# Group norm scale kept out of the stored spectrum and applied at the pole sums and by GpSimd, row statistics between the transforms

### Which function is being tuned?

```python
# layer 0
x = x + conv3x3(gn(x), per-sample weights)        # attention over 4 kernels
# layer 1: Laplace neural operator on v = gn(x), 8 groups of 2 channels
alpha = fft2(v)
A, Bm = 1/(omega1 - pole1), 1/(omega2 - pole2)
S  = einsum('ikpq,oikp,xikq->oxik', residue, A, Bm)
r1 = einsum('biox,oixk->bkox', alpha, S)          # mixes channels per wave number
C  = einsum('biox,oikp->bikpx', alpha, A)         # pole sums
r2 = einsum('bikpx,xikq->bikpq', C, Bm) * residue
x  = x + ifft2(r1).real + (poles of r2 in time) / Nx / Ny

def gn(v):                                        # per sample and group
    return (v - mean) / sqrt(var + 1e-5)
```

### What was edited?

The coefficients are stored without the factor 1/std: ScalarE scales every `wave_y` result by one constant and leaves out the column of wave number zero, which TensorE makes anew from a corrected copy (`column`) once the mean is known. 1/std is applied to the `pole_y` results. The row statistics stand after each group's `wave_x` fold, the sum over partitions after the last one, and `pole_y` and `pole_x` run three steps later in `ORDER`. In the mixing stage GpSimd multiplies each half block by 1/std into a buffer `V` of its own (`normal`), in the order in which `high` and `low` then read it; the block in `D` stays as loaded, and `finish` adds to that. `normal` of a half block starts two half blocks earlier than `raw` did.

```diff
-LAG_Y, LAG_E, LAG_M = 4, 6, 7
-SUM_AT = 2
+LAG_Y, LAG_E, LAG_M = 4, 9, 10
+SUM_AT = NG
...
+        if k == LAG_E:
+            order.append(("column", 0, 0))
...
+                sp.wait_ge(col_ok, n + 1)
...
-                def take_mean(g):
-
-                    dve.wait_ge(z_sum, NG * n + g + 1)
-                    z0 = Z[:, 0, 2 * g:2 * g + 2, 0]
-                    dve.tensor_tensor(z0, z0, sm[:, 4, g:g + 1].broadcast_to([P, 2]), ALU.add).then_inc(z_fixed, 1)
-
...
-                lk(rows_stats(Y, 1, range(NG)))
+                for g in range(NG):
+                    wave_x(g)
+                    rows_stats(Y, 1, (g,)).then_inc(rows_done, 1)
+                dve.wait_ge(rows_done, NG * n + NG)
...
-                wave_x(0)
...
-                wave_x(1)
-                wave_x(2)
 
                 dve.wait_ge(stat_sum, n + 1)
-                lk(dve.tensor_copy(sm[:, 1], psS[:, 0:NG]))
-                lk(dve.tensor_tensor(sm[:, 2], sm[:, 1], sm[:, 1], ALU.mult))
-                lk(dve.tensor_tensor(sm[:, 3], psS[:, NG:2 * NG], sm[:, 2], ALU.subtract))
+                lk(dve.tensor_copy(sm[:, 1:3].rearrange("p a g -> p (a g)"), psS[:, 0:2 * NG]))
+                lk(dve.tensor_scalar(sm[:, 4], sm[:, 1], -2.0 * W, None, ALU.mult))
+                dve.wait_ge(z_sum, NG * n + NG)
+                dve.tensor_tensor(zc[:].rearrange("p (g i) -> p g i", g=NG), Z[:, 0, :, 0].rearrange("p (g i) -> p g i", g=NG),
+                                  sm[:, 4].rearrange("p (g o) -> p g o", o=1).broadcast_to([P, NG, 2]), ALU.add).then_inc(z_fixed, 1)
+                lk(dve.tensor_tensor(sm[:, 0], sm[:, 1], sm[:, 1], ALU.mult))
+                lk(dve.tensor_tensor(sm[:, 3], sm[:, 2], sm[:, 0], ALU.subtract))
...
+                dve.wait_ge(col_filled, n + 1)
+                dve.tensor_scalar(Cv(s)[:, 0, :, 0], psS[:, 32:32 + C], back, None, ALU.mult).then_inc(col_ok, 1)
...
-                take_mean(0)
-                wave_x(3)
-                take_mean(1)
...
-                for g in range(4, NG):
-                    take_mean(g - 2)
-                    wave_x(g)
-                take_mean(NG - 2)
-                take_mean(NG - 1)
...
+                    elif kind == "column":
+                        pe.wait_ge(z_fixed, n + 1)
+                        pe.matmul(psS[:, 32:32 + C], dft_y[:, 0], zc[:], start=True, stop=True).then_inc(col_filled, 1)
                     elif kind == "pole_y":
                         f = FILL[kind, g, h]
+                        if g == 0:
+                            pe.wait_ge(col_ok, n + 1)
...
-                        if (g, h) == (0, 0):
+                        if (g, h) == (NG - 3, 0):
                             act.wait_ge(var_ok, n + 1)
                             act.activation(sm[:, 5], sm[:, 3], ACT.Sqrt).then_inc(rooted, 1)
-                            act.wait_ge(scale_ok, n + 1)
+                        if h == 0:
+                            act.wait_ge(rows_done, NG * n + g + 1)
+                    elif g == 0:
+                        act.wait_ge(scale_ok, n + 1)
+                    act.wait_ge(c_filled, FILLS * n + f + 1)
+                    pair = psC[:, f % 2].rearrange("p (i k) -> p i k", i=2)
+                    if kind == "pole_y":
+                        act.activation(Eb[:, g % 2].rearrange("p i t m -> p (i t m)"), psC[:, f % 2], ACT.Identity, scale=r2[:, g:g + 1]).then_inc(c_emptied, 1)
                     else:
-                        dst = Eb[:, g % 2].rearrange("p i t m -> p (i t m)")
-                    act.wait_ge(c_filled, FILLS * n + f + 1)
-                    if kind == "wave_y":
-                        act.activation(dst, psC[:, f % 2], ACT.Identity, scale=r2[:, g:g + 1]).then_inc(c_emptied, 1)
-                    else:
-                        act.activation(dst, psC[:, f % 2], ACT.Identity).then_inc(c_emptied, 1)
+                        a = 1 - h
+                        act.activation(Cc[:, h, 2 * g:2 * g + 2, a:], pair[:, :, a:], ACT.Identity, scale=keep["scale"][:, 1:2]).then_inc(c_emptied, 1)
...
-                dve.tensor_tensor(pairs(hl[:, 1, 1]), spectrum(g, s, u, x), pairs(hl[:, 0, 1]), ALU.subtract).then_inc(h_low, 1)
+                dve.tensor_tensor(plane(hl[:, 1, 1]), V[x][:], plane(hl[:, 0, 1]), ALU.subtract).then_inc(h_low, 1)
...
-                dve.wait_ge(raw_ok, 2 * U + f // 2 + 1)
                 dve.wait_ge(mixed, 4 + 4 * U + f + 1)
...
+                act.wait_ge(v_ok, X + 1)
                 act.wait_ge(mixed, 4 * (NU * g + u) + 2 * x + 2)
-                act.activation(pairs(high_low[x][:, 0, 1]), spectrum(g, s, u, x), ACT.Identity).then_inc(h_high, 1)
+                act.activation(plane(high_low[x][:, 0, 1]), V[x][:], ACT.Identity).then_inc(h_high, 1)
...
-            def raw(g, s, u, x):
-
-                pool.wait_ge(s_spread, 4 + 2 * (NU * g + u) + x + 1)
-                v = half_block(g, s, u, x)
-                pool.tensor_tensor(v, v, stdp[:].rearrange("p (n o) -> p n o", o=1).broadcast_to([P, B, 32]), ALU.mult).then_inc(raw_ok, 1)
+            def normal(g, s, u, x):
+
+                if u % 2 == 0 and x == 0:
+                    pool.wait_ge(d_in[2 * s + u // 2], loaded(g, s))
+                pool.wait_ge(s_spread, 2 * (NU * g + u) + x + 3)
+                by = rstd[:].rearrange("p (a n b) -> p a n b", a=1, b=1).broadcast_to([P, 16, B, 2])
+                pool.tensor_tensor(V[x][:].rearrange("p (k n e) -> p k n e", n=B, e=2), spectrum(g, s, u, x), by, ALU.mult).then_inc(v_ok, 1)
```

More of the change, by code:

```diff
@@ L555, in wave_phase @@
         sm = sb("sm", [P, 8, NG])
-        r2 = sb("r2", [P, NG])
+        r2, zc = sb("r2", [P, NG]), sb("zc", [P, C])
         psV = ctx.enter_context(nc.psum_tensor("psV", [P, 2, 2, 512], F32))
@@ L569, in wave_phase @@
         own, mean_ok = sem("own1"), sem("mean_ok")
+        rows_done, col_filled, col_ok = sem("rows_done"), sem("col_filled"), sem("col_ok")
         part_stats, stat_sum, var_ok, rooted, scale_ok, z_fixed = (sem(s) for s in ("part_stats", "stat_sum", "var_ok", "rooted1", "scale_ok", "z_fixed"))
@@ L731, in body @@
                         dve.wait_ge(rr_stored, 16 * n + 16)
-                        dve.tensor_scalar(rr[:], psS[:, P:2 * P], 0.5 / (PIX * H_SCALE), None, ALU.mult).then_inc(rr_ok, 1)
+                        dve.tensor_scalar(rr[:], psS[:, P:2 * P], 0.5 / PIX, None, ALU.mult).then_inc(rr_ok, 1)
                 dve.wait_ge(v_emptied, PAIRS * n + 2 + NGR)
-                lk(rows_stats(Y, 1, range(NG)))
+                for g in range(NG):
+                    wave_x(g)
+                    rows_stats(Y, 1, (g,)).then_inc(rows_done, 1)
+                dve.wait_ge(rows_done, NG * n + NG)
                 sv = st[:].rearrange("p g h q (e v) -> p (g h) (q e) v", e=2)
@@ L754, in body @@
                 dve.tensor_scalar(sm[:, 3], sm[:, 3], EPS, None, ALU.add).then_inc(var_ok, 1)
-                lk(dve.tensor_scalar(sm[:, 4], sm[:, 1], -2.0 * W, None, ALU.mult))
+                dve.wait_ge(col_filled, n + 1)
+                dve.tensor_scalar(Cv(s)[:, 0, :, 0], psS[:, 32:32 + C], back, None, ALU.mult).then_inc(col_ok, 1)
                 lk(dve.tensor_scalar(sm[:, 7], sm[:, 1], back, None, ALU.mult))
@@ L766, in body @@
                 lk(dve.tensor_scalar(sm[:, 6], sm[:, 6], 0.5, None, ALU.mult))
-                lk(dve.reciprocal(r2[:], sm[:, 6]))
-                dve.tensor_scalar(r2[:], r2[:], back, H_SCALE, ALU.mult, ALU.mult).then_inc(scale_ok, 1)
+                dve.reciprocal(r2[:], sm[:, 6]).then_inc(scale_ok, 1)
                 dve.tensor_copy(keep["std2"][:, bass.ds(n, 1), :], sm[:, 6:7])
-                for g in range(4, NG):
-                    take_mean(g - 2)
-                    wave_x(g)
-                take_mean(NG - 2)
-                take_mean(NG - 1)
                 if not last:
@@ L879, in body @@
                         if h == 0:
-                            pe.wait_ge(z_fixed, NG * n + g + 1)
+                            pe.wait_ge(z_sum, NG * n + g + 1)
                         else:
@@ L960, in body @@
                     if kind == "wave_y":
-                        dst = Cc[:, h, 2 * g:2 * g + 2].rearrange("p i k -> p (i k)")
-                        if (g, h) == (0, 0):
+                        if (g, h) == (NG - 3, 0):
                             act.wait_ge(var_ok, n + 1)
                             act.activation(sm[:, 5], sm[:, 3], ACT.Sqrt).then_inc(rooted, 1)
-                            act.wait_ge(scale_ok, n + 1)
-                    else:
-                        dst = Eb[:, g % 2].rearrange("p i t m -> p (i t m)")
-                    act.wait_ge(c_filled, FILLS * n + f + 1)
-                    if kind == "wave_y":
-                        act.activation(dst, psC[:, f % 2], ACT.Identity, scale=r2[:, g:g + 1]).then_inc(c_emptied, 1)
-                    else:
-                        act.activation(dst, psC[:, f % 2], ACT.Identity).then_inc(c_emptied, 1)
+                        if h == 0:
```

(31 more changed lines are left out.)

### What did one profiled run look like?

How to read it: one execution, slowest core, us unless ns; L and a number is a source line. 1 busy time by engine, 2 the same in 40 slices (tenths; PEclk the granted TensorE clock), 3 DMA queues, 4 the chain that set the end, 5 groups by cost and what they waited for, 6 DMA issues and landing times. The chain is left out here.

```text
span 7525.7 us, 203616 instructions
## 1 busy us (share of the span) xinstructions
PE 5901.9 (78%) x84432; PEld 5164.2 (69%) x84432; DVE 5113.5 (68%) x8970; ACT 3415.1 (45%) x4761; POOL 1735.6 (23%) x675
## 2 busy tenths in 40 slices
PE   0018888888888888888924778778778599999999
PEld 0017777777777777777823666667667488888888
DVE  8945665555655556665689999899999555555555
ACT  0015444445444445444413777667667233333333
POOL 4712212222212222212102444444444000000000
PEclk9989999999999999999967999999999799999999
DMA  8745555554555555555402443343443466566654
GB/s 353 315 100 97 89 104 102 99 98 85 100 100 105 97 104 91 91 103 103 84 24 83 156 159 144 152 159 139 156 159 137 116 174 169 164 173 174 174 168 142
DMA packets 925164, 1004.60 MB, mean 133 GB/s; under 512 B 65070, under 2 KB 903342, under 8 KB 903470
## 3 DMA queue, kind: packets, MB, share of 16 engines
q1 hardware_dynamic: 924334, 992.40, 50.1%
HBM read 587.44 MB, written 404.82 MB: 132 GB/s over the span
## 5 line engine op out<-in xcount | busy, mean ns | idle before, releaser
L856 PE MATMUL psV<-ws,X 128*128 128x96 f16 x24768 | 1113.5, 210 | 235.3 <-issue 127.1
L815 POOL TENSOR_TENSOR X<-raw_x,X 128x2048 f16<-128x2048 f32 x192 | 690.4, 3596 | 2551.9 <-ACT raw_x L934 2551.9
L856 PEld LDWEIGHTS psV<-ws,X 128*128 128x128 f16 x24768 | 1104.6, 100 | 242.9 <-issue 133.3
L1482 PEld LDWEIGHTS psX<-HL,SB 128*128 128x128 f16 x24384 | 791.4, 100 | 352.0 <-issue 313.3
L1482 PE MATMUL psX<-HL,SB 128*128 128x64 f16 x24384 | 816.8, 196 | 247.5 <-DVE SB L1302 204.3
L946 ACT ACTIVATE halves<-psV 128x480 f32<-128x480 f32 (+2 forms) x544 | 312.2, 574 | 1324.6 <-PE psV L856 843.1
L721 DVE TENSOR_TENSOR U<-psV,halves 128x480 f32<-128x480 f32 (+1 forms) x576 | 503.1, 961 | 398.3 <-ACT halves L946 398.3
L1416 POOL TENSOR_TENSOR D<-D,stdp 128x1024 f32<-128x1024 f32 x256 | 493.0, 1926 | 975.0 <-DVE SB L1302 975.0
L871 PE MATMUL psV<-const,U 128*128 128x128 f32 x4096 | 568.3, 301 | 157.2 <-DVE U L694 96.2
L871 PEld LDWEIGHTS psV<-const,U 128*128 128x128 f32 x4096 | 545.8, 215 | 200.3 <-DVE U L694 108.2
L1693 PEld LDWEIGHTS psB<-inv,Zr 128*128 128x128 f32 x4096 | 618.1, 191 | 52.6
(11 more groups left out here) (280 smaller groups left out, 9523.3 us busy)
## 6 DMA issues: line engine op xcount, KB each, us to landing
raw_x<-in_x SPq DMA_DIRECT2D x1248, 128.0 KB, 5.1
x_in<-in_x SPq DMA_DIRECT2D x32, 4096.0 KB, 12.7
coef<-U SPq DMA_DIRECT2D x128, 1024.0 KB, 8.8
D<-coef SPq DMA_DIRECT2D x64, 2048.0 KB, 12.8
coef<-D SPq DMA_DIRECT2D x64, 2048.0 KB, 7.7
G<-coef SPq DMA_DIRECT2D x128, 1024.0 KB, 10.7
out<-O SPq DMA_DIRECT2D x128, 1024.0 KB, 4.5
raw_x<-in_x SPq DMA_DIRECT2D x160, 48.0 KB, 1.8
```

The lines of the kernel that those rows point to most:

```text
L815: pool.tensor_tensor(Xs[1][:, j0:j1, 1:W + 1], raw_x[:, c % 2, 0:j1 - j0], Xs[0][:, j0:j1, 1:W + 1], ALU.subtract).then_inc(normed, 1)
L856: mm = pe.matmul(out[:, (j - j0) * NO:(j - j0 + 1) * NO], Xs[xr][:, j, h * P + dx:h * P + dx + P], ws[wr][:, dx], start=(t + dx == 0), sto ...
L1482: mm = pe.matmul(acc[:, :, b], S[:, p, 2 * (HEADS * (f % 2) + b) + q], column(moving[r][q], b), start=(q + t == 0), stop=(q + t == 3))
```

### What were the times without the change?

| what | value |
|---|---|
| time, median of 3 runs | 7514.86 us (7511.99 to 7546.8) |
| the profiled execution's own time, and its span | 7527.53 us, 7525.7 us |
| wave stage, 370 to 3800 us: busy TensorE, VectorE, ScalarE, GpSimd | 2861.59, 2002.26, 1553.33, 700.29 us of 3430 |
| mixing stage, 4000 to 5900 us: the same | 1435.69, 1735.71, 1301.86, 827.05 us of 1900 |
| inverse stage, 5900 to 7526 us: the same | 1588.78, 847.01, 548.62, 0.00 us of 1626 |
| TensorE's granted clock in these three, as a share of full speed | 0.95, 0.91, 0.99 |

### Did it help?

The edit cost 1.3% of the run time.

The changed kernel takes 7621.34 us (median of 3 runs, 7621.01 to 7633.36) against 7514.86 us: 1.0134 times as long, with a 95% interval of 1.0089 to 1.0178. Its profiled execution has a span of 7619.1 us, 93.4 more than before. The stages show where these lie. From the start to the last product of the wave stage it takes 3880.8 us instead of 3810.1, 70.8 more; from there to the first product of the mixing stage 7.8 more; from there to the first product of the inverse transform (L1681 before) 14.8 more; the rest is the same.

What follows compares the result with a forecast made beforehand. TensorE was taken as nearly full in the wave stage, VectorE as full in mixing. 7514.9 us minus 48 (1.5 us in 32 samples), mixing unchanged, gave 7467 us, with 7385 to 7580 holding it 8 times in 10.

Steps and rivals of the forecast that it cites:

- The old gaps go: Wave stage: TensorE's waits per sample of 3.0 us for the first x fold and 1.6 us for scaled coefficients both go.
- the prediction's new terms: Wave stage: new TensorE gaps, about 3 us ahead of the sum over partitions and about 2 us ahead of first `pole_y`.
- About 3 us ahead of the sum: Wave stage: copy 0.6, fold 1.3, last statistics 0.57, chained operations some 1.8 us, partly covered by `wave_y`, leave about 3 us.
- the prediction's 1.5 us won per sample: Wave stage: net gain counted from 1 to 3 us less per sample; over 32 samples, 48 us less.
- 2.33 us case: Wave stage: a small VectorE operation sat behind a GpSimd one for 2.33 us; such waits may lose part of the gain.
- About 2 us ahead of the first pole sum: Wave stage: the root stands between ScalarE's 2.1 us norms, and its lateness holds the first `pole_y` by about 2 us.
- The mixing stage stays: Mixing stage: VectorE is full, `normal` takes 1.91 us like `raw`, `low` and `high` gain nothing; stage time unchanged.
- the way to the slower side: Mixing stage: GpSimd's paired walk takes 2.5 us, `low` ends 0.6 us later, 151 us more; slower by over 0.5%: 0.24.

### Why was the prediction wrong?

**The main cause.** The loss lies in the wave stage, 70.8 of 93.4 us. The change puts the sum over partitions and the root of the variance where other engines' work for the next sample stands in the way. First, a VectorE operation of the statistics on 8 elements waits for a GpSimd subtraction of 3.94 us and lasts 3.90 us instead of 0.17, in 31 of 32 samples, so TensorE idles 7.36 us ahead of the sum. Second, the root stands in ScalarE's order behind a norm of the next sample's input, so the first pole sum comes 1.9 us late; and that norm's input comes by DMA some 10 us after its buffer is free, which holds the root as soon as the sum comes earlier. Freeing the statistics from the subtraction and covering them with one more product pair left the kernel at 7588 us; moving the last four norms behind the root alone left it at 7565; all three together gave 7402 us, 1.7% less than before the change. The new order itself is thus not slow; its two waits are, and each hides part of what the other's removal gives: of the time before, the first two remedies win some 0.5% (not clear of noise), the norms alone 0.8%, all three 3.0%. Whether the remedies would help the kernel before as well wasn't tried.

**The old gaps go: right for most.** The wait of 3.0 us a sample for the first x fold fell to 0.3 us. The gaps behind ScalarE's copies of the pole sums fell from 1.7 us to 0.2. Ahead of the first pole sum, where TensorE had waited 1.6 us, it still waits 1.9, as the prediction's new terms had it.

**About 3 us ahead of the sum: the step that failed, a mis-sized term.** The prediction added up the last fold, the last statistics and a chain of small operations. The gap measured 7.36 us. The plain chain was sized well: with the subtraction held away the gap was 3.63 us. The other 3.7 us are the 8-element operation behind GpSimd. With 7.36 us in place of about 3, the prediction's 1.5 us won per sample become some 2.9 lost; the wave stage lost 2.2 (70.8 us in 32 samples). The prediction had seen a 2.33 us case of this and allowed for "part" of the gain, without asking where the next subtraction would fall: the norm that releases it ended at 2075.66 us, 0.14 us before the operation began. The Trainium skill, "SBUF — State Buffer", section "Who interferes with whom", says that whichever of VectorE and GpSimd issues first gets the shared port pair for the whole instruction and the other blocks, and that a VectorE instruction with at most one SBUF input, outside the two-port modes, is free of it. The traces agree: the blocked operation ended 0.02 us after GpSimd's, and inside another subtraction a similar small operation that read PSUM took 0.24 us, while the next one, from SBUF to SBUF, took 3.44. By that rule these two blocked operations, with one SBUF input each, would have been in a two-port mode, which no run here shows.

**About 2 us ahead of the first pole sum, because the root stands between ScalarE's norms: right, in size (1.9 us) and mechanism.** In the sample looked at, the norm ahead of the root took 2.09 us and started without a wait, its input having landed at least 1.1 us earlier; with the last four norms moved behind the root alone, the gap fell to 0.5 us. What the hand count left out is the load close behind. Once the sum came earlier, ScalarE waited for that norm's DMA: with the subtraction held away alone the gap rose to 3.5 us, and with the sum one pair later as well to 7.3 us (ScalarE's wait was 5.7 us in one sample). That is why taking away the 3.7 us won only 36 us in the wave stage. Before the change ScalarE waited for the same load too, 41.0 us in 20 samples, but the root stood ahead of all these norms, so only a copy of a pole sum came late, the gap of 1.7 us above.

**Left out: the clock.** Behind the long gap TensorE runs at half its full clock (0.50 granted); in the sample looked at, four products and the first pole sum took 6.38 and 3.57 us instead of 3.76 and 2.05, 4.1 us in all. The gaps of before cost clock too (0.66 granted just behind the wait for the first x fold), so only the difference counts, and it wasn't measured by itself.

**The mixing stage stays: wrong in the operation, nearly right in the time.** GpSimd took 2.17 us instead of the 1.91 assumed, since it reads the block in pairs of elements; `low` ended 1.09 us after it as before, and so 0.25 us later. That is the way to the slower side that the prediction named, at under half its size. Over 256 half blocks it would be 64 us, yet the stage is only 1 to 15 us longer, in six kernels that share its code. With GpSimd's multiplication put into the order in which the block lies the same stage took 1855 us (one execution), 40 less than before. So the rest of the mixing change is worth some 40 us, and the pairs give it back. VectorE, the full engine, shows both: it is busy 1714 us of the stage before, 1766 after and 1710 in plain order, and idle 181, 144 and 145. Which part of the change takes the idle time away wasn't tried; VectorE's waits for the products at `finish` fell from 41.3 to 8.1 us in 1300 us of the stage, and `finish` no longer waits for GpSimd.

**Not predicted: 7.8 us ahead of the mixing stage.** GpSimd's first multiplications no longer wait for a matrix and run at once. Beside them VectorE completes the first band matrices by small operations, and four of these take 1.98 to 2.20 us each instead of 0.25 to 0.28, 7.2 us more in all; each ends within 0.2 us of a GpSimd operation. That GpSimd blocks them is read from these times; no run tried it.

### What carries over to other kernels?

When a chain of small operations moves onto the critical path, list which instructions of other engines fall into its new place: a GpSimd operation of 4 us can make an 8-element VectorE operation last 4 us, and an in-order engine can keep a root behind a load for the next sample. A gap filled by hand should be followed to the second limit, since here each of three remedies alone won some 0.8% and left the next wait standing, and all three together won 3.0%. Off-path work for the next sample belongs behind the chain that the present sample waits for.

### What did the runs show of the hardware?

A VectorE operation on 8 elements that began within 0.1 us after a GpSimd subtraction lasted 3.90 us instead of 0.17 and ended 0.01 to 0.03 us after it, in 31 of 32 samples; with the subtraction held away it took 0.17 us in all 32. GpSimd's multiplication of 1024 float32 elements took 1.91 us when the input was read in runs of 32 elements, and 2.17 us in runs of 2 with 512 bytes from one run to the next; VectorE took 1.21 us alone for a subtraction that read the same pairs, and 1.21 for contiguous data.
